# Cross-attention and expert layer: opening by ScalarE with x by tiles, shared feed-forward in quarter slots

## The diff under test

In the opening, x of batch 0 is loaded in two halves, as before ahead of the key weights and normed, transposed and waited for tile by tile; the transposes of x stand ahead of the first k projection on TensorE. ScalarE adds the bias to the first k and q, writes their high bf16 part and the float32 copy straight from PSUM, and VectorE makes the two lower parts. VectorE's mask tiles for queries 256 to 511 and its work on the second q move behind. The second copy of adj and the second ctx are loaded earlier.

Behind the attention, the shared weights are loaded 64 steps earlier and split at steps 246 and 258 on ScalarE and GpSimd (the low parts were VectorE's). Each slot is cut in four quarters, three passes of an up slot or four of a dn slot, and TensorE gets quarters by a budget of passes at each point: 36 passes at six points ahead of the softmax, nine in each round, the rest behind. The first two gelus and products run ahead of the softmax. The softmax of the first three batches is computed during the last batch's attention; the last batch's follows its logits. The bits of the 15 rounds are made beforehand, the casts of the probabilities into the routing table move behind the rounds, and so do the low parts of expert 0's weights. Expert 0's gathered rows are turned ahead of the last two dn slots, in another PSUM bank. The 12 warming matmuls ahead of the last norm go away. Several tiles lie elsewhere in SBUF.

```diff
-WARM = {"start": 15, "norm": 12, "softmax": 0}
+WARM = {"start": 15}
...
-START = [(-15, "k", 0, "dve", 3), (-13, "xT", 0, "act", 4), (-13, "xT", 1, "act", 5), (-11, "q", 0, "dve", 6),
+START = [(-15, "xT", 0, "act", 4), (-15, "xT", 1, "act", 5), (-13, "k", 0, "act", 3), (-11, "q", 0, "act", 6),
...
-    norms += [(BATCH_STEPS * B + 28, 2, B - 1, 2, False)]
+    norms += [(BATCH_STEPS * B + 29, 2, B - 1, 2, True)]
...
-        for n in range(4 * B):
-            slots.append(("up", n // 4, n % 4))
-            if n % 4 < 2 and n >= 4:
-                slots.append(("dn", n // 4 - 1, 2 * (n % 4)))
+        for b in range(B):
+            for i in range(4):
+                slots.append(("up", b, i))
+                if b and i in (1, 2):
+                    slots.append(("dn", b - 1, 2 * (i - 1)))
         slots += [("dn", B - 1, 0), ("dn", B - 1, 2)]
         ROUNDS = 15
-        AHEAD = [UNITS + 29, UNITS + 36]
+        SHARED_WEIGHTS = [UNITS - 10, UNITS + 2]
+        SHARED_X = [UNITS - 4, UNITS + 6]
+        EARLY = 2
+
...
+        FILLED = [(UNITS + 18, "summed"), (UNITS + 20, "divided"), (UNITS + 22, "turned_out"), (UNITS + 29, "outputs"),
+                  (UNITS + 32, "normed"), (UNITS + 36, "logits")]
+        points = [("summed", 3), ("divided", 3), ("turned_out", 3), ("outputs", 15), ("normed", 3), ("logits", 9)]
+        points += [(n, 9) for n in range(ROUNDS)] + [("ties", 9), ("order", 6), ("turned", 24)]
...
-            load_x(0)
+            for i in range(2):
+                sp.dma_start(x1[:, 2 * i:2 * i + 2, :], x_v[:, 2 * i:2 * i + 2, :]).then_inc(s_x0[i], 16)
...
-                    sp.wait_ge(s_us, 4 * B)
+                if s == UNITS - 44:
+                    sp.wait_ge(s_added, BATCH_STEPS * (B - 1))
+                    sp.wait_ge(s_pv, 16 * (B - 1))
...
                     for G in range(2):
                         load_qk(G)
+                    load_adj(1)
...
+                    load_ctx(1)
...
-                    shared_x_low(0)
+                if s in SHARED_WEIGHTS:
+                    j = SHARED_WEIGHTS.index(s)
+                    pool.wait_ge(s_sw, j + 1)
+                    pool.tensor_tensor(sw_lo[j][:, :], sw_raw[j][:, :], sw_hi[j][:, :].bitcast(F32), ALU.subtract).then_inc(s_swlo, 1)
+                if s in SHARED_X:
+                    shared_x_low(SHARED_X.index(s))
...
+                if j.kind in "qk":
+                    n = int(j.kind == "k")
+                    act.wait_ge(*((s_bqk, 16 * 2) if n else (s_bqs, 1)))
+                    bias, scale = (bqk[:, 1, 0:1], 1.0) if n else (bq_scaled[:, 0:1], -1.0 / DH ** 0.5)
+                    act.activation(parts[n][:, 0, :], m[:, :], ACT.Identity, bias=bias, scale=scale).then_inc(s_high0, 1)
+                    i = act.activation(q32[n][:, :], m[:, :], ACT.Identity, bias=bias, scale=scale)
...
-                if s == UNITS + 23:
-                    split_shared_weights()
-
-            act.wait_ge(s_softin, 1)
-            act.activation(soft[:, :, :], soft[:, :, :], ACT.Exp).then_inc(s_softex, 1)
+                if s in SHARED_WEIGHTS:
+                    shared_weight_high(SHARED_WEIGHTS.index(s))
+                if s in SHARED_X:
+                    shared_x_high(SHARED_X.index(s))
+                if s == UNITS + 30:
+                    for _ in range(EARLY):
+                        gelu_slot()
+                if s == UNITS - 1:
+                    act.wait_ge(s_softin, 1)
+                    act.activation(soft[:, 0:NT - QT, :], soft[:, 0:NT - QT, :], ACT.Exp).then_inc(s_softex, 1)
+
+            act.wait_ge(s_softin, 2)
+            act.activation(soft[:, NT - QT:NT, :], soft[:, NT - QT:NT, :], ACT.Exp).then_inc(s_softex, 1)
...
-            copy_gathered(0, 0)
+                if taken[0] == len(slots) - 2:
+                    copy_gathered(0, 0)
...
-                if t == QT - 1:
+                if n == 0:
+                    i.then_inc(s_xn0, 1)
+                elif t == QT - 1:
...
+            def first_low_parts(kind):
+
+                n = int(kind == "k")
+                q, p, made = q32[n], parts[n], 2 * (n == 0)
+                dve.wait_ge(s_high0, 2 - n)
+                wait_job(dve, kind, 0, 0)
+                link(dve.tensor_tensor(q[:, :], q[:, :], p[:, 0, :], ALU.subtract))
+                dve.tensor_copy(p[:, 1, :], q[:, :]).then_inc(s_parts0, 1)
+                dve.wait_ge(s_parts0, made + 1)
+                dve.tensor_tensor(p[:, 2, :], q[:, :], p[:, 1, :], ALU.subtract).then_inc(s_parts0, 1)
...
+            def soft_in(lo, hi):
+
+                link(dve.tensor_reduce(soft1[:, 0, lo:hi], logits[:, lo:hi, :], AX.X, ALU.max))
+                dve.tensor_tensor(soft[:, lo:hi, :], logits[:, lo:hi, :], soft1[:, 0, lo:hi].unsqueeze(2).to_broadcast([P, hi - lo, E]),
+                                  ALU.subtract).then_inc(s_softin, 1)
...
+            def soft_out(lo, hi, n):
+
+                dve.wait_ge(s_softex, n)
+                link(dve.tensor_reduce(soft1[:, 1, lo:hi], soft[:, lo:hi, :], AX.X, ALU.add))
+                link(dve.reciprocal(soft1[:, 2, lo:hi], soft1[:, 1, lo:hi]))
+                dve.tensor_tensor(probs[:, :, :, :].rearrange("p h s e -> p s h e")[:, lo // 2:hi // 2],
...
+            def round_bits():
+
+                for c in range(3):
+                    i = dve.memset(bits[:, 0, c:c + 1], (c + 1) << 28)
+                link(i)
+                for n in (1, 2, 4, 8):
+                    link(dve.tensor_scalar(bits[:, n:2 * n, :], bits[:, 0:n, :], 2 * n, None, ALU.logical_shift_right))
+                dve.memset(theta[:, :], 0.0)
...
-                if s in (-11, -6):
-                    first_am(2 if s == -11 else 3)
+                if s == -13:
+                    dve.wait_ge(s_bqk, 16 * 2)
+                    dve.tensor_scalar(bq_scaled[:, :], bqk[:, 0, :], -1.0 / DH ** 0.5, None, ALU.mult).then_inc(s_bqs, 1)
+                if s == -11:
+                    first_low_parts("k")
+                if s == -9:
+                    first_low_parts("q")
+                    first_am(2)
                 if s == 0:
                     dve.wait_ge(s_setup, 4)
+                if s == 3:
+                    first_am(3)
...
+                if s == 1:
+                    empty(job["q", 0, 1])
...
-                if s == UNITS + 29:
-                    for j in range(2):
-                        dve.wait_ge(s_sw, j + 1)
-                        dve.tensor_tensor(sw_lo[j][:, :], sw_raw[j][:, :], sw_hi[j][:, :].bitcast(F32), ALU.subtract).then_inc(s_swlo, 1)
+                if s == UNITS - 4:
+                    for i in range(2):
+                        dve.wait_ge(s_stored[i], 16 * STORES[i] * 2 * B)
+                    soft_in(0, NT - QT)
+                if s == UNITS + 2:
+                    soft_out(0, NT - QT, 1)
+                if s == UNITS + 22:
+                    dve.wait_ge(s_us, 4 * B)
+                    round_bits()
...
+                if s == UNITS + 34:
+                    empty_until(4 * EARLY)
...
-            dve.wait_ge(s_us, 4 * B)
             wait_job(dve, "lg", B - 1, 0)
-            then(dve.tensor_reduce(soft1[:, 0, :], logits[:, :, :], AX.X, ALU.max))
-            dve.tensor_tensor(soft[:, :, :], logits[:, :, :], soft1[:, 0, :].unsqueeze(2).to_broadcast([P, NT, E]), ALU.subtract).then_inc(s_softin, 1)
-            dve.wait_ge(s_softex, 1)
...
-                              soft1[:, 2, :].rearrange("p (s h) -> p h s", h=2).unsqueeze(3).to_broadcast([P, 2, NSEG, E]), ALU.mult).then_inc(s_probs, 1)
-            dve.wait_ge(s_probs, 1)
+            soft_in(NT - QT, NT)
+            soft_out(NT - QT, NT, 2)
...
-            dve.wait_ge(s_const, 1)
-            then(dve.tensor_copy(flat_route[:, :, 2], flat))
-            then(dve.tensor_tensor(wres[:, :], flat, flat_route[:, :, 2], ALU.subtract))
-            then(dve.tensor_copy(flat_route[:, :, 3], wres[:, :]))
-            dve.tensor_tensor(flat_route[:, :, 4], wres[:, :], flat_route[:, :, 3], ALU.subtract).then_inc(s_route, 1)
-
-
-
-            for c in range(3):
-                then(dve.memset(bit[:, c:c + 1], (c + 1) << 28))
-            then(dve.memset(theta[:, :], 0.0))
...
-            empty_slot()
             for n in range(ROUNDS):
-                then(dve.tensor_tensor(cand[:, :].bitcast(I32), theta[:, 0:1].bitcast(I32).to_broadcast([P, 3]), bit[:, :], ALU.bitwise_or))
...
-                then(dve.tensor_scalar(bit[:, :], bit[:, :], 2, None, ALU.logical_shift_right))
-                empty_slot()
-                if n >= ROUNDS - PIECES:
-                    low_part(dve, 0, 0, n - ROUNDS + PIECES)
+                empty_until(first_of[n] if n else 4 * EARLY)
...
+            empty_until(first_of["turned"])
+
...
+            dve.tensor_tensor(flat_route[:, :, 4], wres[:, :], flat_route[:, :, 3], ALU.subtract).then_inc(s_route, 1)
...
+            empty_until(first_of["turned"] + 4)
             one_hot(0)
-            empty_slot()
```

(100 more changed lines are left out.)

183 lines of the change are left out of this document (98 added, 85 removed).

## What the kernel has to compute

```python
def _layernorm(x, axis=-1, eps=1e-05):
    m = jnp.mean(x, axis=axis, keepdims=True)
    v = jnp.var(x, axis=axis, keepdims=True)
    return (x - m) / jnp.sqrt(v + eps)
...
def _L0_xattn_ref(query, key, value, adj, mask, Wq, bq, Wk, bk, Wv, bv, Wo, bo):
...
    Q = heads(query, Wq, bq)          # B 4, S 512, E 256, 16 heads of 16
    K = heads(key, Wk, bk)
    V = heads(value, Wv, bv)
    scores = jnp.einsum('bhqd,bhkd->bhqk', Q, K) / jnp.sqrt(jnp.float32(D))
    scores = scores + adj[None, None, :, :]
    scores = jnp.where(mask == 0, jnp.float32(-jnp.inf), scores)
    weights = jax.nn.softmax(scores, axis=-1)
    out = jnp.einsum('bhqk,bhkd->bhqd', weights, V)
    out = out.transpose(0, 2, 1, 3).reshape(b, s, E)
    return jnp.einsum('bse,ef->bsf', out, Wo.T) + bo

def _L0_ffn_ref(hidden_states, gate_w, Wg, Wu, Wd, Sg, Su, Sd):
...
    C = int(T * F_C / E)              # T 2048 tokens, E 16 experts: C 256
    flat_x = hidden_states.reshape(T, d)
    logits = flat_x @ gate_w.T
    scores = jax.nn.softmax(logits, axis=-1).T
    topk_weight, topk_idx = jax.lax.top_k(scores, C)
    xg = flat_x[topk_idx]
    g = jnp.einsum('ecd,eid->eci', xg, Wg)
    u = jnp.einsum('ecd,eid->eci', xg, Wu)
    h = jax.nn.gelu(g, approximate=False) * u
    eo = jnp.einsum('eci,edi->ecd', h, Wd)
    eo = eo * topk_weight[..., None]
    flat_out = jnp.zeros_like(flat_x).at[topk_idx.reshape(-1)].add(eo.reshape(-1, d))
    out = flat_out.reshape(b, s, d)
    sg = hidden_states @ Sg.T
    su = hidden_states @ Su.T
    shared = jax.nn.gelu(sg, approximate=False) * su @ Sd.T
    return out + shared
x = x + _L0_xattn_ref(_layernorm(x, axis=-1), ctx_1024, ctx_1024, adj, mask, ...)
x = x + _L0_ffn_ref(_layernorm(x, axis=-1), gate_w, Wg, Wu, Wd, Sg, Su, Sd)
return x
```

## The kernel as it stood

| what | before |
|---|---|
| time, median of 3 runs (range) | 756.35 us (755.67 to 758.89) |
| the profiled execution's own time | 756.17 us |
| its span in the profile | 754.2 us |
| TensorE, VectorE, ScalarE, GpSimd busy | 710.1, 606.5, 484.7, 236.6 us |
| chain that ended last: TensorE, VectorE, waits for DMA | 74%, 9%, 4% of the span |
| ctx_sb landed for the first k projection | 8.31 us |
| last product with v ended | 345.79 us |
| TensorE busy from 345 to 370 us | 17.0 of 25 us |
| last shared sum on VectorE ended | 452.44 us |
| first matmul of expert 1 | 469.48 us |

### Profiler output for the unedited kernel

One profiled execution on the slowest core, in us unless ns is written; L12 is line 12 of the kernel. 1 busy time (PEld: TensorE's weight loads), 2 busy tenths in 40 slices (PEclk: granted clock), 3 DMA queues, 4 the chain that ended last, 5 costly groups with the idle time before them and its releaser, 6 DMA issues.

```text
span 754.2 us, 14932 instructions
## 1 busy us (share of the span) xinstructions
PE 710.1 (94%) x5258; PEld 567.6 (75%) x5258; DVE 606.5 (80%) x1443; ACT 484.7 (64%) x821; POOL 236.6 (31%) x233
## 2 busy tenths in 40 slices
PE   7799999999999999998699998999999999999994
PEld 4455565666566656655488777999999999999994
DVE  6797897899789887974678857988888888888752
ACT  1587887878787898883213105666666666676652
POOL 7437605361354600004111011233333333333313
PEclk9899999999999999999899999999999999999998
DMA  8584535432451321002500017677777777776622
GB/s 264 142 256 113 141 125 133 102 113 48 144 154 47 93 58 28 30 1 85 196 0 29 29 42 262 218 201 211 214 200 200 208 209 200 210 206 196 168 43 29
DMA packets 78365, 100.82 MB, mean 134 GB/s; under 512 B 5728, under 2 KB 55264, under 8 KB 78304
## 3 DMA queue, kind: packets, MB, share of 16 engines
q1 hardware_dynamic: 72160, 91.65, 40.4%
q0 software_dynamic: 6144, 8.39, 6.4%
HBM read 82.20 MB, written 17.83 MB: 133 GB/s over the span
## 4 chain that ended last, share of the span: by engine, by line
PE 74%; DVE 9%; issue 4%; ACT 4%; DMA 4%; SPq 2%; POOL 1%; DVEq 0%; ACTq 0%
PE ps_t L1230 11%; PE ps_t L1309 7%; PE ps_u L1241 7%; PE ps_t L1310 7%; PE ps_t L1311 7%; PE ps_s L1212 5%; PE ps_s L1427 4%; PE ps_s L1429 4%; PE ps_s L1428 4%; PE ps_u L1309 2%; PE ps_u L1310 2%; PE ps_u L1311 2%; DMA ctx_sb<-in_ctxT 2%; PE ps_m L1263 2%; ACT sp L751 2%
## 5 line engine op out<-in xcount | busy, mean ns | idle before, releaser
L751 ACT ACTIVATE sp<-sp,mn 128x512 f32<-128x512 f32 x256 | 181.9, 725 | 36.8 <-DVE mn L907 35.7
L907 DVE CUSTOM_DVE_ANT_0 sp<-ps_s,am 128x512 f32<-128x512 f32 x256 | 172.2, 684 | 33.6 <-PE ps_s L1212 32.9
L1230 PEld LDWEIGHTS ps_t<-ident,sp 128*128 128x128 f32 x1024 | 121.6, 142 | 76.8 <-issue 41.2
L1230 PE MATMUL ps_t<-ident,sp 128*128 128x128 f32 x1024 | 157.0, 278 | 5.7 <-DVE pt L915 2.4
L1309 PE MATMUL ps_t<-x_hi,w_hi 128*128 128x256 f32 x384 | 110.6, 288 | 2.6 <-DVE x_lo L1148 2.6
L1310 PE MATMUL ps_t<-x_lo,w_hi 128*128 128x256 f32 x384 | 108.0, 281 | 0.0
L1311 PE MATMUL ps_t<-x_hi,w_lo 128*128 128x256 f32 x384 | 107.8, 281 | 0.0
L758 ACT ACTIVATE pt<-ps_t 128x512 f32<-128x512 f32 x160 | 95.0, 594 | 19.1 <-PE ps_u L1241 14.5
L722 POOL DMA_INDIRECT xg<-xn_rows,idx x32 | 38.0, 1187 | 209.6 <-DVE wt L1143 204.8
L1212 PE MATMUL ps_s<-ks,qs 96*128 96x512 bf16 x256 | 98.2, 386 | 4.1 <-DMA ks<-k_parts 4.0
L873 ACT ACTIVATE gl<-ps_t 128x256 f32<-128x256 f32 x96 | 36.8, 384 | 70.7 <-PE ps_t L1311 69.9
(11 more groups left out here) (229 smaller groups left out, 1459.9 us busy)
## 6 DMA issues: line engine op xcount, KB each, us to landing
raw<-in_WgT SPq DMA_DIRECT2D x32, 512.0 KB, 4.1
raw<-in_WuT SPq DMA_DIRECT2D x32, 512.0 KB, 3.7
wd<-in_WdT SPq DMA_DIRECT2D x32, 512.0 KB, 4.3
q_stacks<-parts SPq DMA_DIRECT2D x48, 128.0 KB
qs<-q_stacks SPq DMA_DIRECT2D x15, 384.0 KB, 4.5
mk<-in_mask SPq DMA_DIRECT2D x14, 256.0 KB, 6.2
k_parts<-parts SPq DMA_DIRECT2D x24, 128.0 KB
am<-in_adj SPq DMA_DIRECT2D x3, 1024.0 KB, 7.3
```

Of the source, the lines that this page charges most:

```text
L751: act.activation(sp[u % SP_RING][:, :], sp[u % SP_RING][:, :], ACT.Exp, bias=mn[:, u % SP_RING:u % SP_RING + 1], scale=-1.0).then_inc(s_ex ...
L907: dve.tensor_tensor_reduce(sp[u % SP_RING][:, :], ps_s[u % 3][:, :], am[b % 2][:, qt, :], 1.0, LARGEST, ALU.add, ALU.min, mn[:, u % SP_RIN ...
L1230: i = pe.transpose(ps_t[s % 3][:, P * qt:P * qt + P], sp[(4 * h + qt) % SP_RING][:, P * kt:P * kt + P], ident[:, :])
```

## Forecast, written ahead of the run

The prediction took TensorE in the experts to set the end, so what counts is how much earlier they start. Opening 2.5 + middle 7.5 - 1.5 + expert 1 0.5 = 9 us, to 747 us, 8 in 10 between 738 and 755.5 us.

## Timing with the edit

Faster: a run takes 1.6% less time than it did.

| what | before | after |
|---|---|---|
| time, median | 756.03 us | 745.45 us (744.35 to 746.57) |
| ratio, 95% interval | | 0.9844 (0.9813 to 0.9876) |
| the profiled execution's own time | 756.17 us | 744.35 us |
| its span in the profile | 754.2 us | 742.3 us |
| first and last copy of finished attention sums on ScalarE | 66.86, 345.81 us | 62.73, 342.55 us |

The change makes the kernel 10.6 us faster. The table follows the gain through the profiled executions, whose spans differ by 11.9 us. The first finished sums are 4.1 us earlier, the last ones only 3.3 us; the last shared sum is 13.6 us earlier, expert 1 13.5 us, the end 11.9 us. So the opening gives 4.1 us, the last batch of the attention takes 0.9 us back, the stretch from there to the last shared sum gives 10.3 us, and the experts take 1.6 us back.

What follows compares the result with a forecast made beforehand.

Steps and rivals of the forecast that it cites:

- The frame of the forecast: Behind the attention: TensorE sets the end; 320 shared feed-forward passes, 73 us, stay, and only its idle time can go.
- The opening: Start of the kernel: stores of k and q parts some 2.5 us earlier, with everything behind them moving along.
- earlier stores of the bf16 parts of q and k: Opening: ScalarE relieves VectorE of two operations of 0.5 to 1.2 us per tensor, so stores come some 2.5 us earlier.
- The middle: Last attention product at 345.8 us to the experts: taking about half of 16 us gives 7.5 us.
- its four terms, 8.0, 3.0, 3.4 and 2.5 us: Middle: 8.0 us idle from 345 to 370, then 3 us idle plus clock 0.83 in 20 us, about 2.5 us warming.
- Casts and bit constants: Behind the softmax, before the rounds: the three casts and the bit constants leave the chain, some 4 us.
- rounds of nine passes: Routing rounds: nine passes cut a round from 3.7 to about 2.7 us, but passes taken out return after the rounds.
- The change between gelu and exp on ScalarE: Middle: an early gelu puts this change on the chain; together with the three-batch softmax it costs 1.5 us.
- the softmax of three batches: Middle: it falls on a full VectorE; together with the gelu and exp change it costs 1.5 us.
- Expert 1 was to start 0.5 us sooner: After the last shared sum: expert 1 still waits for weights; 0.5 us of the 3.45 us idle there is gained.
- The way to slower: Rounds: VectorE and TensorE wait 0.5 us each round; opening: ScalarE delays 3 us; 758 us, chance of slower 0.09.

## Afterwards

### Why the prediction was right

The forecast was 747 us, 9 us less than before, and 745.45 us was measured, 10.6 less. The kernel is an attention; then a serial stretch that routes the tokens, in which VectorE and TensorE fix each expert's threshold in 15 rounds while TensorE works off the shared feed-forward in passes (one matmul of 128x512, 0.23 us); then the experts. The frame of the forecast held: behind the attention TensorE has a fixed amount of work, and the gain is the time in which it did nothing useful. **The main cause of the measured outcome** is that TensorE's idle time between the last product with v, which ends the attention, and the last sum of the shared feed-forward fell from 13.8 to 7.9 us, with 2.8 us of warming matmuls and 2.6 us of work at the lower clock gone too; this stretch became 10.3 us shorter. With the passes ahead of the softmax taken out of the changed kernel, this stretch grew by 12.6 us, 8.8 of them idle, and the kernel by 14.0 us, while the rounds kept their length (39.6 us against 38.2). The opening adds 4.0 us, measured alone.

That the sum came out so close is in part luck. In the profiled executions the opening gave 4.1 us and the stretch behind the attention 10.3, both more than forecast and with nothing to take off for the softmax; 0.9 us lost in the attention and 1.6 us in the experts, neither of them forecast, went against that.

- **The opening was put at 2.5 us and gave 4.0** (752.58 us with the opening alone). The forecast counted on earlier stores of the bf16 parts of q and k, from which the later scores are made. That term was too large: in the changed kernel the stores of q began 1.3 us earlier and not 2.5, those of k 1.3 us later. And the clock was left out: with the opening alone the first score that waits for the reloaded parts came 1.0 us earlier, and the other 2.4 of the 3.45 us by which the first finished attention sums came earlier arose behind it. There the clock before was 0.66 over 10 us after a wait of 3.96 us, and 1.00 with the new opening. So the forecast's own mechanism gave about 1 us; that the clock gave the larger part is read from the windows of both kernels and was not tested by itself. The last 0.6 us came behind the attention and stay unexplained.
- **The middle was put at 7.5 us and gave 10.3.** The forecast took about half of 16 us of idle time, low clock and warming (its four terms, 8.0, 3.0, 3.4 and 2.5 us, add up to 16.9); counted over the whole stretch, 11.3 of 19.2 us went (13.8 idle, 2.8 warming and 2.6 low clock before), and 0.6 us of other work moved in. Casts and bit constants, put at some 4 us, took VectorE 2.9 us in the trace before. The clock was named, but what a shorter idle stretch returns was not worked out: putting softmax, casts and bits back on the chain cost 4.8 us, and filling the idle wait with useless matmuls took 2.0 of these away again.
- **That rounds of nine passes do not shorten the stretch by themselves** held: TensorE idled for 2.0 us in the rounds, before 2.3 us, and with a whole slot of 12 or 16 passes put back into each round 2.2 us. What the forecast did not see is that early routing has a use of its own: with whole slots the kernel took 749.23 us, in part since TensorE then waits 3.4 us for the gathered rows of expert 0.
- **The change between gelu and exp on ScalarE was put on the chain, with the softmax of three batches 1.5 us; it is off it.** The timeline of ScalarE in the changed kernel:

```profile
356.99 1.28 ACT L892 ACT_TABLE_LOAD   x1
358.91 0.26 ACT L892 ACTIVATE soft<-soft 128x64 f32<-128x64 f32 x1 [0.64 <-DVE soft L1089]
359.19 1.28 ACT L859 ACT_TABLE_LOAD   x1
360.48 0.60 ACT L859 ACTIVATE sgl<-ps_t 128x512 f32<-128x512 f32 x1
```

  The table was loaded while TensorE and VectorE still made the logits; the exp then waited 0.64 us for VectorE. The Trainium skill, page "ScalarE: Activation LUTs", section "What ACT_TABLE_LOAD costs", puts a load at about 1283 ns, and a whole switch with a drain at about 2.66 us; the trace agrees on the load, 1.28 us, but the switch back to gelu took 1.31 us, from the end of the exp at 359.17 us to the gelu at 360.48. What does cost is 0.9 us in the last batch of the attention, where the lead over the kernel before falls from 4.1 to 3.3 us. The softmax of three batches is not the reason: with it put back behind the logits, 279.9 us passed between the first and the last copy of finished sums, in the changed kernel 279.8 and before 278.9. ScalarE and GpSimd also split the shared weights there; that this caused it was not tested.
- **Expert 1 was to start 0.5 us sooner after the last shared sum.** It did not: 17.1 us against 17.0. Its weights are loaded behind the last shared sum, and the chain of waits from there has the same steps in both kernels: a load of 4.6 us before and 4.7 us after, then VectorE's work on the weights and the rows.
- **The experts cost 1.6 us more, which the forecast had not at all.** One expert takes 18.07 us instead of 17.96, with the same matmuls. With the opening changed alone and the tiles in their old places it is 17.96 too, with the new places and any version of the middle 18.07.

The way to slower that the forecast named did not occur: rounds in which VectorE and TensorE wait for each other by 0.5 us each would have made 7.5 us, and TensorE idled 2.0 us in all 15; and ScalarE delayed only k's stores, by 1.3 us and not 3.

### What to carry to other kernels

When an engine has a fixed amount of work beside a serial chain, add up its idle time, its useless work and its time at a low clock over the whole stretch; that is what a new order can win, and a shorter step of the chain is worth nothing unless one of the three shrinks or something behind the chain, such as a gather, gets its lead. An idle wait of TensorE costs more than its length, because the work behind it may run at half the clock: put useful passes there, and where there are none, even useless matmuls can pay (2.0 us here). The table load on ScalarE was free here because it fell into another engine's step.

### What the runs showed of the hardware

In the kernel before, waits of 3.96 us in the opening and 5.35 us ahead of the first count of the rounds brought TensorE to the lower of its two clocks, 1.2 GHz for 2.4 (0.66 over 10 us, 0.51 over 5.3 us). A pass of 128x512 then took 0.43 us and not 0.23. The fall is not the same in every run: after an idle stretch of 2.0 us ahead of the first count the changed kernel kept 1.00, while the kernel with a whole slot in each round, with the same 2.0 us there, lost clock in its rounds (0.97 over 51.5 us). And in the opening of the changed kernel the clock fell too, to 0.79 over this window, in which no single wait was longer than 0.47 us (columns: length; busy time of TensorE's matmuls, its weight loads, VectorE, ScalarE, GpSimd; clock, DMA share, GB/s):

```profile
20.00:28.00 8.00, 6.49 (x15) 2.33 (x15) 6.83 (x19) 4.67 (x8) 2.31 (x3) 0.79 0.46 137
```

The kernel with only two whole slots ahead of the softmax, which has several waits there, spread over 6.0 us in six runs; the one with 16 useless matmuls in its wait for the first count spread over 0.1 us in four. The Trainium skill, page "TensorE: Matmul & The Clock Gate", section "What's actually happening", says that the lower clock is the default state and that activity lifts it; the trace agrees, with 0.57 behind an idle wait and 1.00 behind the same wait filled.

The same matmuls of the experts ran a little slower in all six kernels that have the tiles in new places in SBUF, with TensorE busy throughout and the clock at 1.00. Gate and up passes of the experts, groups of matmuls by line, mean ns of one, from 520 to 720 us, before and after:

```profile
L1311 PE MATMUL ps_t<-x_hi,w_lo 128*128 128x256 f32 x267 | 74.9, 281 | 0.0
L1310 PE MATMUL ps_t<-x_lo,w_hi 128*128 128x256 f32 x266 | 74.8, 281 | 0.0
```

```profile
L1416 PE MATMUL ps_t<-x_hi,w_lo 128*128 128x256 f32 x262 | 74.1, 283 | 0.0
L1415 PE MATMUL ps_t<-x_lo,w_hi 128*128 128x256 f32 x261 | 73.8, 283 | 0.0
```

283 ns instead of 281, on average; an expert takes 0.11 us more. That the places do it is a suspicion: the same six kernels also have the changed middle, and no run moved a tile by itself.
